# Quantised feed-forward: scaling moved to ScalarE, products redistributed, next x turned earlier

## The chip, the cores and the metric

The kernel runs on the 8 cores of one Trainium2 chip. Every core runs the same program and writes the output of one of the 8 batches. The metric is the device time of the slowest core in microseconds (us), and the median of three runs is given. The profiler's page is of one execution, on its slowest core (core 0).

## The reference, cut to what matters

Two decoder layers, each with self-attention, cross-attention and a feed-forward; x has 8 batches of 512 tokens with 256 features. The change touches the feed-forward of the first layer only:

```python
def _act_fake_quant(x, clip_factor):
    scale = jax.nn.sigmoid(clip_factor) * jnp.max(jnp.abs(x)) / QMAX
    return jnp.clip(_ste_round(x / scale), -QMAX - 1.0, QMAX) * scale
xq = _act_fake_quant(x, clip_x[0])                      # x: layer-normed, 8 x 512 x 256
gate = jnp.einsum('bsh,ih->bsi', xq, _weight_fake_quant(w_gate))   # 704 hidden units
up = jnp.einsum('bsh,ih->bsi', xq, _weight_fake_quant(w_up))
h = _act_fake_quant(jax.nn.silu(gate) * up, clip_down[0])
return jnp.einsum('bsi,hi->bsh', h, _weight_fake_quant(w_down))
```

The scale of `h` needs the largest |h| over all 8 batches. So each core computes `h` for all batches and keeps the maxima, and only its own batch, which comes last, goes through the last product.

## The kernel before, in words

The stages follow one another with a barrier between them: layer-0 mixing, `quantised_ffn`, the core's own batch through the second layer's attentions (`own_batch`), and `fp4_ffn`. Only `quantised_ffn` (L1253) and its set-up (L1578) change.

`quantised_ffn` has a loop of 8 turns, one for each batch b. The 704 hidden units lie in FT = 6 tiles of 128 (the last has 64). Every engine runs its own list of instructions in the written order, and semaphores tie the lists together:

- x of a batch is scaled to (x - mean) * rq into `xs`. GpSimd does rows 0 and 1 with a subtraction and a multiplication (`scale_x`, L1336 and L1339; two batches ahead, after its second tile), VectorE rows 2 and 3 with one instruction each (L1374).
- VectorE rounds and clips in two instructions (`round_x`, L1378 into `xs` and L1383 into `xq`), for batch b + 1, in turn b behind tile 0.
- TensorE transposes `xq` in 8 pieces (`turn_x`, L1430) behind tile TURN_AFTER of turn b. The matmuls of later tiles stand behind it in its list. ScalarE copies the result out (`copy_xqt`, L1462) behind tile COPY_AFTER.
- TensorE computes each tile's gate and up with two matmuls each (L1448). There are PRODUCTS = 3 pairs of banks, so tile i waits until tile i - 3 has been read.
- ScalarE computes `gate` = silu (L1473) for every tile, into one of GATES = 3 buffers, and waits until tile i - 3's product has used it. For tiles in POOL_TILES it also copies `up` out of PSUM (L1479), since their product is made by GpSimd (L1349). The other tiles' products are made by VectorE straight from PSUM (L1390).
- VectorE reduces each tile of `h` to its largest |h| (`largest`, L1396), two tiles behind (MAXIMA_LAG), the last two of a turn at its end.
- SyncE meanwhile reorders the core's own x through DRAM and loads later weights. The own batch's `rq` is made by VectorE at the start of turn 5 (L1403).

Before the loop ScalarE's table for silu is loaded (L1484), and x of batches 0 and 1 is scaled.

Of the kernel before, what the change touches and what calls it, by code (L numbers as in the profile page):

```python
# [14 lines left out]
ALU = mybir.AluOpType  # L15
# [37 lines left out]
FR = [min(P, F - P * i) for i in range(FT)]  # L53
QMAX = 127.0

POOL_TILES = (0, 1, 3, 4)
DVE_TILES = tuple(i for i in range(FT) if i not in POOL_TILES)
GATES = 3

PRODUCTS = 3  # L60

POOL_ROWS = 2

SCALE_AFTER = 1
ROUND_AHEAD = 1

ROUND_AFTER, TURN_AFTER, COPY_AFTER = 0, 4, 4
MAXIMA_LAG = 2

ROUND = 1.5 * 2 ** 23  # L70
# [2 lines left out]
def at(start, n):  # L73

    return slice(start, start + n)
# [1177 lines left out]
def quantised_ffn(nc, ins, g):  # L1253
# [3 lines left out]
    with Stage(nc) as ctx:  # L1257
        def sb(name, shape, dt=F32):
            return ctx.enter_context(nc.sbuf_tensor(name, shape, dt))

        def sem(name, per=1):
            return Tally(owned(nc, ctx, name), per)
# [4 lines left out]
        sd = sb("sd", [P, D])  # L1267
        level = sb("level", [P, 2, 2])
        rq = sb("rq", [P, NX])
        peak_all = sb("peak_all", [P, 2])  # L1270
        peak_turned, level_done = sem("peak_turned"), sem("level_done")

        setup_quantised(nc, g, sw, sd, level, rq, peak_all, peak_turned, level_done)

        with ExitStack() as inner:
            ctx2 = inner
# [7 lines left out]
            gate = sb("gate", [P, GATES, S])  # L1284
            up = sb("up", [P, len(POOL_TILES), S])
            hmax = sb("hmax", [P, FT * B])
            scaled, dve_scaled = sem("scaled", 2), sem("dve_scaled", TT - POOL_ROWS)
            rounded = sem("rounded", 2)
            turned = sem("qturned", 1)
            xqt_done = sem("xqt_done", 1)  # L1290
# [34 lines left out]

            @block.gpsimd
            def _(pool):
                def scale_x(b, first=False):


                    if not first:
                        pool.wait_ge(rounded.sem, rounded.at(b - 1, 2))
                    if b == OWN:
                        pool.wait_ge(own_rq.sem, 1)
                    rows, tiles = xs[:, 0:POOL_ROWS, :], at(b * TT, POOL_ROWS)
                    pool.tensor_tensor(rows, x[:, tiles, :], mean_rstd[:, tiles, 0].unsqueeze(2).broadcast_to([P, POOL_ROWS, D]),  # L1336
                                       ALU.subtract).then_inc(scaled.sem, 1)
                    pool.wait_ge(scaled.sem, scaled.at(b, 1))
                    pool.tensor_tensor(rows, rows, rq[:, tiles].unsqueeze(2).broadcast_to([P, POOL_ROWS, D]), ALU.mult)\  # L1339
                        .then_inc(scaled.sem, 1)  # L1340

                def multiply(b, n, first=False):

                    i = POOL_TILES[n]

                    pool.wait_ge(up_copied.sem, up_copied.at(b, n + 1))
                    if not first:
                        pool.wait_ge(hmax_done.sem, hmax_done.at(b - 1, i + 1))
                    pool.tensor_tensor(h[:, i, :], up[:, n, :], gate[:, i % GATES, :], ALU.mult).then_inc(pool_h.sem, 1)  # L1349

                def turn(b, first=False, last=False):

                    for n in range(len(POOL_TILES)):
                        multiply(b, n, first)
                        if n == SCALE_AFTER and b + 2 < B:
                            scale_x(b + 2)

                pool.memset(h[FR[-1]:P, FT - 1, :], 0.0).then_inc(h_padded.sem, 1)
                pool.wait_ge(h_padded.sem, 1)
                scale_x(0, first=True)  # L1360
                scale_x(1)
                pipelined(pool, turn)

            @block.vector
            def _(dve):
                def round_x(b):

                    if b:
                        dve.wait_ge(rounded.sem, rounded.at(b - 1, 2))
                    if b == OWN:  # L1370
                        dve.wait_ge(own_rq.sem, 1)
                    for t in range(POOL_ROWS, TT):
                        n = b * TT + t
                        dve.tensor_scalar(xs[:, t, :], x[:, n, :], mean_rstd[:, n, 0:1], rq[:, n:n + 1], ALU.subtract, ALU.mult)\  # L1374
                           .then_inc(dve_scaled.sem, 1)
                    dve.wait_ge(dve_scaled.sem, dve_scaled.at(b + 1, 0))
                    dve.wait_ge(scaled.sem, scaled.at(b, 2))
                    dve.tensor_scalar(xs[:, :, :], xs[:, :, :], ROUND, ROUND + QMAX, ALU.add, ALU.min).then_inc(rounded.sem, 1)  # L1378
                    dve.wait_ge(rounded.sem, rounded.at(b, 1))

                    if b:
                        dve.wait_ge(turned.sem, turned.at(b - 1, 1))
                    dve.tensor_scalar(xq[:, :, :], xs[:, :, :], ROUND - QMAX - 1, ROUND, ALU.max, ALU.subtract).then_inc(rounded.sem, 1)  # L1383

                def multiply(b, i):

                    n = FR[i]
                    dve.wait_ge(up_done.sem, up_done.at(b, i + 1))
                    dve.wait_ge(silu_done.sem, silu_done.at(b, i + 1))
                    dve.scalar_tensor_tensor(h[0:n, i, :], pb[3 + 2 * (i % PRODUCTS)][0:n, :], sw[0:n, 1, i:i + 1],  # L1390
                                             gate[0:n, i % GATES, :], ALU.mult, ALU.mult).then_inc(dve_h.sem, 1)

                def largest(b, i):

                    dve.wait_ge(*hidden(b, i))
                    dve.tensor_reduce(hmax[0:FR[i], FT * b + i:FT * b + i + 1], h[0:FR[i], i, :], AX.X, ALU.max,  # L1396
                                      apply_absolute_value=True).then_inc(hmax_done.sem, 1)

                def turn(b, first=False, last=False):

                    if b == OWN - 2:
                        dve.wait_ge(own_read.sem, 16 * 2)
                        dve.tensor_scalar(rq[:, own_tiles], mean_rstd[:, own_tiles, 1], level[:, 0, 1:2], None, ALU.mult)\  # L1403
                           .then_inc(own_rq.sem, 1)
                    for i in range(FT):
                        if i in DVE_TILES:
                            multiply(b, i)
                        if i >= MAXIMA_LAG:
                            largest(b, i - MAXIMA_LAG)
                        if i == ROUND_AFTER and b + ROUND_AHEAD < B:  # L1410
                            round_x(b + ROUND_AHEAD)
                    for i in range(FT - MAXIMA_LAG, FT):
                        largest(b, i)

                dve.memset(hmax[:, :], 0.0).then_inc(padded.sem, 1)
                dve.wait_ge(padded.sem, 1)
                round_x(0)
                pipelined(dve, turn)
                dve.wait_ge(hmax_done.sem, hmax_done.at(B, 0))
                dve.tensor_reduce(peak[:, 1:2], hmax[:, :], AX.X, ALU.max).then_inc(peak_done.sem, 1)  # L1420
                dve.wait_ge(peak_done.sem, 1)
# [34 lines left out]

            @block.scalar
            def _(act):
                def copy_xqt(b):

                    act.wait_ge(turned.sem, turned.at(b, 1))
                    act.activation(xqt[:, b % 2, :, :], pb[0][:, :].bitcast(BF16).rearrange("p (k n) -> p k n", k=KT), ACT.Copy)\  # L1462
                       .then_inc(xqt_done.sem, 1)

                def turn(b, first=False, last=False):

                    for i in range(FT):
# [7 lines left out]
                        if i in POOL_TILES:  # L1475
                            act.wait_ge(up_done.sem, up_done.at(b, i + 1))
                            if not first:
                                act.wait_ge(pool_h.sem, pool_h.at(b - 1, POOL_TILES.index(i) + 1))
                            act.activation(up[0:n, POOL_TILES.index(i), :], pb[3 + 2 * (i % PRODUCTS)][0:n, :], ACT.Copy,  # L1479
                                           scale=sw[0:n, 1, i:i + 1]).then_inc(up_copied.sem, 1)  # L1480
                        if i == COPY_AFTER and not last:
                            copy_xqt(b + 1)

                act.activation(gate[:, 0, 0:1], ones[:, 0:1], ACT.Silu)  # L1484
                copy_xqt(0)
                pipelined(act, turn)

# [87 lines left out]
    dve.wait_ge(level_done.sem, 3 * n + 3)  # L1575


def setup_quantised(nc, g, sw, sd, level, rq, peak_all, peak_turned, level_done):  # L1578

    ident, ones, pb, mean_rstd = (g[k] for k in ("ident", "ones", "banks", "mean_rstd"))  # L1580
    with ExitStack() as ctx:
# [6 lines left out]
        w_scale = g["w_scale"]  # L1588
        diag = sb("diag", [P, KT, P])
        diag_done = sem("diag_done")  # L1590
        sd_done = sem("sd_done")
        block = ctx.enter_context(nc.Block())

        @block.vector
        def _(dve):
# [3 lines left out]

            dve.tensor_scalar(sw[:, :, :], w_scale[:, 0:2, :], level[:, 0, 0:1], None, ALU.mult)  # L1600
            others = at(0, OWN * TT)
            dve.tensor_scalar(rq[:, others], mean_rstd[:, others, 1], level[:, 0, 1:2], None, ALU.mult)
            dve.wait_ge(sd_done, 1)
            dve.tensor_copy(sd[:, :], pb[6][:, 0:D])

# [1075 lines left out]
```

## Time and profile before

| | |
|---|---|
| median of 3 runs | 750.64 us (750.3 to 751.53) |
| time of the profiled execution | 751.84 us |
| its span on the slowest core | 750.1 us (cores: 745.6 to 750.1) |
| mean granted TensorE clock, core 0 | 0.853 of full speed |
| window 425 to 500 us (the loop): PE busy | 56.67 us |
| the same window: VectorE busy | 62.19 us |
| the same window: ScalarE busy | 55.61 us |
| the same window: GpSimd busy | 53.62 us |

A timeline row gives start, duration, engine, line, operation, output and inputs, shapes and count; in brackets stands how long the engine was idle before it and which instruction ended that. Merged rows (x2, x3) give the time from the first start to the last end. ScalarE's and VectorE's instructions overlap a little with the next one, so the distance from start to start is shorter than a busy time.

### The profile page before, as it was taken

How to read it: one execution, taken by the hardware profiler on the slowest of the kernel's cores; microseconds unless marked ns; L12 is line 12 of the kernel's file. 1: busy time of each engine (PE TensorE's matmuls, PEld its weight loads, DVE VectorE, ACT ScalarE, POOL GpSimd, SP SyncE). 2: the span in 40 equal slices, each digit the busy share in tenths (PEclk: the TensorE clock that was granted, in tenths of full speed). 3: DMA queues.
4: the chain of work that ended last, by engine and by line, in shares of the span. 5: the costliest groups of instructions: out<-in, count | busy, mean ns of one | idle time of the engine just before them, and what ended most of it. 6: DMA issues, size and time to landing. Idle time of an engine off the chain costs nothing. (4 is left out here: it accounts for less than half of the span.)

```text
span 750.1 us, 9292 instructions; the slowest of 8 cores (745.6 to 750.1 us)
## 1 busy us (share of the span) xinstructions
PE 568.5 (76%) x3351; PEld 293.8 (39%) x3356; DVE 485.4 (65%) x990; ACT 247.3 (33%) x414; POOL 253.1 (34%) x265
## 2 busy tenths in 40 slices
PE   4596988897788889898754477757647999574596
PEld 4334443544345354545233233224311323343364
DVE  2504667878668767776877588878664571553673
ACT  0202525243151515233430387751301344211020
POOL 0300416153170715243451477834100262301241
PEclk9786999899799989899785598878855999879698
DMA  6600202003020201001000471000394000000000
GB/s 207 180 34 2 67 1 85 2 1 123 0 85 1 85 1 43 16 1 57 0 1 0 102 250 32 1 0 1 76 137 40 1 1 1 1 0 0 1 0 29
DMA packets 19781, 31.28 MB, mean 42 GB/s; under 512 B 4293, under 2 KB 12942, under 8 KB 19606
## 3 DMA queue, kind: packets, MB, share of 16 engines
q1 hardware_dynamic: 19734, 30.68, 15.5%
q8 instruction: 27, 0.44, 0.2%
q14 instruction: 20, 0.16, 0.1%
HBM read 28.00 MB, written 2.90 MB: 41 GB/s over the span
## 5 line engine op out<-in xcount | busy, mean ns | idle before, releaser
L443 POOL TENSOR_SCALAR_AFFINE_SELECT pt<-pt 128x1024 f32<-128x1024 f32 x64 | 69.4, 1106 | 202.5 <-ACT pt L526 202.3
L526 ACT ACTIVATE pt<-psum 128x1024 f32<-128x1024 f32 x64 | 61.9, 1018 | 67.4 <-PE psum L673 67.4
L609 PE MATMUL psum<-wckv,xt 128*128 128x512 f32 x128 | 75.4, 732 | 0.8 <-ACT xt L498 0.8
L883 DVE TENSOR_REDUCE top<-psum 128x8 f32<-128x264 f32 (+1 forms) x64 | 50.2, 823 | 33.4 <-PE psum L646 33.3
L1826 POOL TENSOR_SCALAR_AFFINE_SELECT d_pt<-d_pt 128x128 f32<-128x128 f32 (+1 forms) x48 | 23.1, 487 | 88.3 <-ACT d_pt L1899 88.2
L671 PE MATMUL psum<-qt,kpad 32*128 32x512 f32 x256 | 40.8, 710 | 13.0 <-ACT pt L526 13.0
L609 PEld LDWEIGHTS psum<-wckv,xt 128*128 128x128 f32 x128 | 38.3, 316 | 26.3 <-issue 18.5
L641 PE MATMUL psum<-kpad,qt 32*128 32x258 f32 (+3 forms) x512 | 31.6, 362 | 21.3 <-DVE top L883 16.1
L2145 DVE TENSOR_REDUCE d_top<-psum 128x1 f32<-128x384 f32 (+3 forms) x44 | 27.4, 641 | 27.5 <-PE psum L1962 26.9
L1349 POOL TENSOR_TENSOR h<-up,gate 128x512 f32<-128x512 f32 x32 | 41.1, 1303 | 10.4 <-ACT up L1479 5.4
L1999 PE MATMUL psum<-d_pt,d_v 128*32 128x512 f32 (+3 forms) x128 | 43.5, 449 | 0.9 <-ACT d_nd L1856 0.5
L2001 PE MATMUL psum<-d_pt,pick 128*32 128x512 f32 (+3 forms) x128 | 43.5, 450 | 0.0
L695 PE MATMUL psum<-pt,v 128*32 128x512 f32 x256 | 38.1, 671 | 3.3 <-POOL pt L443 3.2
L1899 ACT ACTIVATE d_pt<-psum 128x512 f32<-128x512 f32 (+1 forms) x48 | 24.6, 526 | 35.1 <-PE psum L1982 35.0
L1473 ACT ACTIVATE gate<-psum,sw 128x512 f32<-128x512 f32 (+1 forms) x48 | 32.4, 692 | 9.4 <-PE psum L1448 5.5
L1448 PE MATMUL psum<-xqt,q_wg 128*128 128x512 bf16 (+1 forms) x93 | 32.4, 431 | 4.0 <-ACT xqt L1462 2.2
L1448 PE MATMUL psum<-xqt,q_weight 128*128 128x512 bf16 (+1 forms) x94 | 32.6, 432 | 0.1
L1396 DVE TENSOR_REDUCE hmax<-h 128x1 f32<-128x512 f32 (+1 forms) x48 | 30.2, 675 | 3.7 <-POOL h L1349 3.6
L641 PEld LDWEIGHTS psum<-kpad,qt 32*128 32x128 f32 x512 | 18.6, 198 | 35.2 <-DVE top L883 26.0
L913 DVE STREAM_TRANSPOSE nt<-psum 128x512 f32<-128x512 f32 x32 | 22.7, 710 | 14.7 <-PE psum L695 14.7
L729 PE MATMUL psum<-wvo,ctx_t 128*128 128x256 f32 x128 | 31.8, 391 | 0.0
L617 PE MATMUL psum<-xt,wq 128*128 128x512 f32 x64 | 29.5, 604 | 0.0
(345 smaller groups left out, 1174.6 us busy)
## 6 DMA issues: line engine op xcount, KB each, us to landing
xin<-in_x SPq DMA_DIRECT2D x8, 512.0 KB, 6.2
ctx_t<-in_ctx_t SPq DMA_DIRECT2D x8, 512.0 KB, 4.7
xres<-in_x_mirrored SPq DMA_DIRECT2D x8, 512.0 KB, 3.9
parts_dram<-d_part SPq DMA_DIRECT2D x2, 768.0 KB, 7.5
d_qs<-parts_dram SPq DMA_DIRECT2D x12, 128.0 KB, 6.6
d_ks<-parts_dram SPq DMA_DIRECT2D x12, 128.0 KB, 7.2
rot<-in_rot SPq DMA_DIRECT2D x1, 1024.0 KB, 12.3
raw_weight<-in_l0f_down SPq DMA_DIRECT2D x1, 704.0 KB, 6.1
```

The lines of the kernel that those rows point to most:

```text
L443: pool.affine_select(out=p, in_=p, pattern=[[0, 2], [1, S]], compare_op=ALU.is_ge, fill=0.0, base=1, channel_multiplier=-CF).then_inc(mask ...
L526: act.activation(pt[:, n % 2, 2 * i:2 * i + 2, :], quad[:, 2 * i:2 * i + 2, :], ACT.Exp, scale=D ** -0.5)\
L609: last = pe.matmul(KV[:, :], xt[:, k, i:i + CF * (NC - 1) + 1:CF], wckv[:, i, k, :], start=i == 0 and k == 0, stop=i == CF - 1 and k == KT ...
L641: pe.matmul(scores_of(r, t), qt[group(r), b % 2, f, P * t:P * (t + 1)], kpad[group(r), b % 2, f, :, 0:nk], start=t == tiles[0], stop=False ...
L671: pe.matmul(quad[:, r, :], kpad[group(r), b % 2, f, e, 0:NC], qt[group(r), b % 2, f, :], start=True, stop=False)
L695: last = pe.matmul(PV[group(r), :], v[:, b % 2, 8 * f + 2 * r + e, :], pt[:, n % 2, r, :], start=True, stop=True)
L883: last = dve.tensor_reduce(top[:, t, :, 2 * f:2 * f + 2], quad[:, :, OFF[t]:OFF[t] + 2 * nk].rearrange("p r (e k) -> p r e k", e=2), AX.X, ...
L1349: pool.tensor_tensor(h[:, i, :], up[:, n, :], gate[:, i % GATES, :], ALU.mult).then_inc(pool_h.sem, 1)
L1448: done = pe.matmul(pb[j + 2 * (i % PRODUCTS)][0:n, :], w[:, k, P * i:P * i + n], xqt[:, b % 2, k, :], start=k == 0, stop=k == KT - 1)
L1473: act.activation(gate[0:n, i % GATES, :], pb[2 + 2 * (i % PRODUCTS)][0:n, :], ACT.Silu, scale=sw[0:n, 0, i:i + 1])\
L1999: pe.matmul(pb[5 + s][c:c + 32, q0:S], v[:, kt, DV1 * head:DV1 * (head + 1)], p, start=j == 0, stop=j == 2, skip_group_check=True)
L2001: last = pe.matmul(pb[7][cd:cd + 32, q0:S], pick[:, s, :], p, start=j == 0 and s == 0, stop=j == 2 and s == 1, skip_group_check=True)
```

## The change

Tiles 1 and 4 of `h` are multiplied by GpSimd, tiles 0, 2, 3 and 5 by VectorE (before: 0, 1, 3, 4 and 2, 5). All four rows of x are scaled by ScalarE, with four activations of the form scale * x + bias, whose bias is a new buffer `x_shift` = -mean * rq; in turn b they stand for batch b + 2 between tile 4 and tile 5. Turning x is moved from behind tile 4 to behind tile 2, copying it from tile 4 to tile 3. Before the loop ScalarE scales batches 0 and 1, and only then copies the turned batch 0.

```diff
-POOL_TILES = (0, 1, 3, 4)
+POOL_TILES = (1, 4)
-POOL_ROWS = 2
-SCALE_AFTER = 1
+SCALE_AFTER = 4
-ROUND_AFTER, TURN_AFTER, COPY_AFTER = 0, 4, 4
+ROUND_AFTER, TURN_AFTER, COPY_AFTER = 0, 2, 3
...
             @block.gpsimd
-                def scale_x(b, first=False):
-                    if not first:
-                        pool.wait_ge(rounded.sem, rounded.at(b - 1, 2))
...
-                        if n == SCALE_AFTER and b + 2 < B:
-                            scale_x(b + 2)
...
-                scale_x(0, first=True)
-                scale_x(1)
             @block.vector
                 def round_x(b):
...
-                    for t in range(POOL_ROWS, TT):
-                        n = b * TT + t
-                        dve.tensor_scalar(xs[:, t, :], x[:, n, :], mean_rstd[:, n, 0:1], rq[:, n:n + 1], ALU.subtract, ALU.mult)\
-                           .then_inc(dve_scaled.sem, 1)
-                    dve.wait_ge(dve_scaled.sem, dve_scaled.at(b + 1, 0))
-                    dve.wait_ge(scaled.sem, scaled.at(b, 2))
+                    dve.wait_ge(scaled.sem, scaled.at(b, 1))
                     dve.tensor_scalar(xs[:, :, :], xs[:, :, :], ROUND, ROUND + QMAX, ALU.add, ALU.min).then_inc(rounded.sem, 1)
...
                 def multiply(b, i):
...
+                    if b:
+                        dve.wait_ge(hmax_done.sem, hmax_done.at(b - 1, i + 1))
...
                     if b == OWN - 2:
...
+                        dve.wait_ge(own_rq.sem, 1)
+                        dve.scalar_tensor_tensor(x_shift[:, own_tiles], mean_rstd[:, own_tiles, 0], -1.0, rq[:, own_tiles],
+                                                 ALU.mult, ALU.mult).then_inc(own_rq.sem, 1)
...
             @block.scalar
+                def scale_x(b):
+                    if b:
+                        act.wait_ge(rounded.sem, rounded.at(b - 1, 2))
+                    if b == OWN:
+                        act.wait_ge(own_rq.sem, 2)
+                    for t in range(TT):
+                        n = b * TT + t
+                        last = act.activation(xs[:, t, :], x[:, n, :], ACT.Identity, bias=x_shift[:, n:n + 1], scale=rq[:, n:n + 1])
+                    last.then_inc(scaled.sem, 1)
...
+                        if i == SCALE_AFTER and b + 2 < B:
+                            scale_x(b + 2)
                         if i == COPY_AFTER and not last:
                             copy_xqt(b + 1)
...
                 act.activation(gate[:, 0, 0:1], ones[:, 0:1], ACT.Silu)
+                scale_x(0)
+                scale_x(1)
                 copy_xqt(0)
```

The set-up makes `x_shift` for the other seven batches with one VectorE instruction behind `rq` (L1602).

## Rows read from the trace of the kernel before

**Rows 1.** Waits in the window 425 to 500: us in total, times, longest.

```profile
POOL xs L1336 <- DVE xq L1383: 8.8, 5, 2.0
```

**Rows 2.** Timeline of turn 3, all engines (start, duration, engine, line).

```profile
455.66 1.69 DVE L1374 TENSOR_SCALAR xs<-x,mean_rstd,rq 128x256 f32<-128x256 f32 x2
455.74 1.27 ACT L1473 ACTIVATE gate<-psum,sw 128x512 f32<-128x512 f32 x2
457.38 0.69 DVE L1378 TENSOR_SCALAR xs<-xs 128x1024 f32<-128x1024 f32 x1
458.11 0.69 DVE L1383 TENSOR_SCALAR xq<-xs 128x1024 bf16<-128x1024 f32 x1
458.71 0.74 DVE L1390 SCALAR_TENSOR_TENSOR h<-psum,sw,gate 128x512 f32<-128x512 f32 x1
458.86 0.62 PE L1430 MATMUL psum<-ident,xq 128*128 128x128 bf16 x8 [1.29 <-DVE xq L1383]
458.88 1.04 POOL L1336 TENSOR_TENSOR xs<-x,mean_rstd 128x512 f32<-128x512 f32 x1 [1.69 <-DVE xq L1383]
459.38 1.86 DVE L1396 TENSOR_REDUCE hmax<-h 128x1 f32<-128x512 f32 x3
459.51 1.02 ACT L1462 ACTIVATE xqt<-psum 128x1024 bf16<-128x1024 bf16 x1 [0.77 <-PE psum L1430]
...
460.43 0.67 ACT L1473 ACTIVATE gate<-psum,sw 64x512 f32<-64x512 f32 x1
...
460.99 2.50 POOL L1349 TENSOR_TENSOR h<-up,gate 128x512 f32<-128x512 f32 x2
...
463.52 1.27 DVE L1396 TENSOR_REDUCE hmax<-h 128x1 f32<-128x512 f32 x2 [0.54 <-POOL h L1349]
...
464.72 1.68 DVE L1374 TENSOR_SCALAR xs<-x,mean_rstd,rq 128x256 f32<-128x256 f32 x2
```

**Rows 3.** Timeline, ScalarE, in layer-0 mixing.

```profile
125.09 2.08 ACT L491 ACTIVATE xh<-xin,shift,rstd 128x256 f32<-128x256 f32 x4 [1.34 <-DVE shift L868]
127.07 1.91 ACT L526 ACTIVATE pt<-psum 128x1024 f32<-128x1024 f32 x2
```

**Rows 4.** Timeline, a gate on TensorE and the silu that waits for it.

```profile
434.43 0.60 PE L1448 MATMUL psum<-xqt,q_wg 128*128 128x512 bf16 x2 [0.70 <-ACT xqt L1462]
...
435.07 0.69 ACT L1473 ACTIVATE gate<-psum,sw 128x512 f32<-128x512 f32 x1 [0.15 <-PE psum L1448]
```

**Rows 5.** Timeline, TensorE in turn 4: transposes, then tile 5.

```profile
467.91 1.00 PE L1430 MATMUL psum<-ident,xq 128*128 128x128 bf16 x8 [1.97 <-DVE xq L1383]
...
468.84 1.06 PE L1448 MATMUL psum<-xqt,q_wg 128*64 128x512 bf16 x2
...
469.70 1.06 PE L1448 MATMUL psum<-xqt,q_weight 128*64 128x512 bf16 x2
```

**Rows 6.** Windows: us, busy (instructions) of PE, PEld, DVE, ACT, POOL; PEclk; DMA; GB/s.

```profile
459.00:460.00 1.00, 0.96 (x11) 0.58 (x10) 1.00 (x3) 0.49 (x1) 0.92 (x2) 1.00 0.17 11
468.00:469.00 1.00, 1.00 (x9) 0.80 (x10) 1.00 (x2) 0.05 (x1) 0.97 (x1) 0.50 0.00 0
```

**Rows 7.** Timeline, ScalarE at the start of the loop.

```profile
418.40 1.28 ACT L1484 ACT_TABLE_LOAD   x1 [16.04 <-PEq L1581]
...
424.19 1.02 ACT L1462 ACTIVATE xqt<-psum 128x1024 bf16<-128x1024 bf16 x1 [4.29 <-PE psum L1430]
...
427.20 0.69 ACT L1479 ACTIVATE up<-psum,sw 128x512 f32<-128x512 f32 x1 [0.17 <-PE psum L1448]
```

**Rows 8.** Timeline, VectorE, first instruction of turn 5.

```profile
473.76 0.54 DVE L1403 TENSOR_SCALAR rq<-mean_rstd,level 128x4 f32<-128x4 f32 x1
```

**Rows 9.** Timeline, the last maxima of the loop.

```profile
498.15 1.86 DVE L1396 TENSOR_REDUCE hmax<-h 128x1 f32<-128x512 f32 x3
```

**Rows 10.** Timeline, GpSimd and VectorE in turn 6.

```profile
485.50 3.33 POOL L1349 TENSOR_TENSOR h<-up,gate 128x512 f32<-128x512 f32 x2 [0.34 <-ACT up L1479]
...
486.07 1.63 DVE L1383 TENSOR_SCALAR xq<-xs 128x1024 bf16<-128x1024 f32 x1
```

More of the change, by code:

```diff
@@ L1269, in quantised_ffn @@
         rq = sb("rq", [P, NX])
+        x_shift = sb("x_shift", [P, NX])
         peak_all = sb("peak_all", [P, 2])
         peak_turned, level_done = sem("peak_turned"), sem("level_done")
-        setup_quantised(nc, g, sw, sd, level, rq, peak_all, peak_turned, level_done)
+        setup_quantised(nc, g, sw, sd, level, rq, x_shift, peak_all, peak_turned, level_done)
         with ExitStack() as inner:
@@ L1286, in quantised_ffn @@
             hmax = sb("hmax", [P, FT * B])
-            scaled, dve_scaled = sem("scaled", 2), sem("dve_scaled", TT - POOL_ROWS)
+            scaled = sem("scaled")
             rounded = sem("rounded", 2)
@@ L1327, in _ @@
             def _(pool):
-                def scale_x(b, first=False):
-                    if not first:
-                        pool.wait_ge(rounded.sem, rounded.at(b - 1, 2))
[L1333 to L1340, printed above, removed]
                 def multiply(b, n, first=False):
@@ L1366, in round_x @@
                 def round_x(b):
[L1368 to L1371, printed above, removed]
-                    for t in range(POOL_ROWS, TT):
-                        n = b * TT + t
-                        dve.tensor_scalar(xs[:, t, :], x[:, n, :], mean_rstd[:, n, 0:1], rq[:, n:n + 1], ALU.subtract, ALU.mult)\
-                           .then_inc(dve_scaled.sem, 1)
-                    dve.wait_ge(dve_scaled.sem, dve_scaled.at(b + 1, 0))
-                    dve.wait_ge(scaled.sem, scaled.at(b, 2))
+                    dve.wait_ge(scaled.sem, scaled.at(b, 1))
                     dve.tensor_scalar(xs[:, :, :], xs[:, :, :], ROUND, ROUND + QMAX, ALU.add, ALU.min).then_inc(rounded.sem, 1)
@@ L1575, in level_steps, with setup_quantised @@
     dve.wait_ge(level_done.sem, 3 * n + 3)
-def setup_quantised(nc, g, sw, sd, level, rq, peak_all, peak_turned, level_done):
+def setup_quantised(nc, g, sw, sd, level, rq, x_shift, peak_all, peak_turned, level_done):
     ident, ones, pb, mean_rstd = (g[k] for k in ("ident", "ones", "banks", "mean_rstd"))
@@ L1590, in setup_quantised @@
         diag_done = sem("diag_done")
-        sd_done = sem("sd_done")
+        sd_done, rq_done = sem("sd_done"), sem("rq_done")
         block = ctx.enter_context(nc.Block())
@@ L1601, in _ @@
             others = at(0, OWN * TT)
-            dve.tensor_scalar(rq[:, others], mean_rstd[:, others, 1], level[:, 0, 1:2], None, ALU.mult)
+            dve.tensor_scalar(rq[:, others], mean_rstd[:, others, 1], level[:, 0, 1:2], None, ALU.mult).then_inc(rq_done, 1)
+            dve.wait_ge(rq_done, 1)
+            dve.scalar_tensor_tensor(x_shift[:, others], mean_rstd[:, others, 0], -1.0, rq[:, others], ALU.mult, ALU.mult)
             dve.wait_ge(sd_done, 1)
```

## The prediction, written before the changed kernel was timed

> **What bounds the kernel now.** I read the spans of the cores, then the windows of the loop, its waits, and last the timeline of one turn, where the reader is to follow which instruction starts as soon as which other ends. Only the loop of `quantised_ffn` changes, and a barrier stands on each side, so its length moves the whole time one to one. No engine is full there (the table above: VectorE 62.19 of 75 us, TensorE 56.67). The waits show GpSimd's scaling waiting for VectorE's rounding [rows 1]. The timeline closes that into a ring [rows 2]: VectorE scales at 455.66, rounds at 457.38 and 458.11, which releases GpSimd at 458.88; GpSimd scales twice and multiplies tiles 3 and 4 from 460.99 on for 2.50; VectorE's maxima of tiles 4 and 5 start at 463.52 as soon as the product is there; and at 464.72 VectorE scales again. One turn is 464.72 - 455.66 = 9.06 us. ScalarE has slack in it.
>
> **The change part by part.** GpSimd's scaling goes, and with it the old ring: nothing now makes GpSimd wait for the rounding. The question is what ring comes instead, so I walk one turn from the start of VectorE's product of tile 0 (call it 0) with start-to-start distances.
>
> VectorE: product 459.38 - 458.71 = 0.67, first rounding 458.11 - 457.38 = 0.73, and the transposes start 458.86 - 458.11 = 0.75 after the second rounding's start [rows 2]. So TensorE can turn x at 0.67 + 0.73 + 0.75 = 2.15. Tile 3's matmuls now stand behind the transposes. These last 0.62, but are pipelined with what follows; the next matmuls started 0.65 behind, themselves waiting for a product; I take 0.55, bounds 0.46 and 0.65. Gate of tile 3 starts at 2.70. Its silu starts 435.07 - 434.43 = 0.64 later [rows 4]: 3.34.
>
> ScalarE's list from there, in its fixed order: silu 3, copy of x, silu 4, up 4, four scalings, silu 5. A silu or up occupies 1.27 - 0.69 = 0.58 and the copy 460.43 - 459.51 = 0.92 [rows 2]. The scaling has its own form in an earlier stage: four activations 128x256 with bias and scale from SBUF took 127.07 - 125.09 = 1.98 until the next instruction started [rows 3]. So: copy at 3.92, silu 4 at 4.84, up 4 at 5.42, scalings at 6.00, silu 5 at 7.98. The product of tile 5 needs that silu: 0.69 busy plus 0.06 to release, as from 458.11 to 458.86 [rows 2], so it starts at 8.73. VectorE meanwhile is through with its products 2 and 3 and maxima 0 to 2 at 3.34 + 0.75 + 0.67 + 2 x 0.59 = 5.94 (a maximum occupies (1.86 - 0.69) / 2 = 0.59 [rows 2]) and stands still for 2.8 us, because maxima 3, 4, 5 and the next turn's product 0 are all queued behind product 5. They take 0.67 + 3 x 0.59 = 2.44, and the next turn starts at **11.17** against 9.06 now. The next silu 0 is ready long before (ScalarE is free at 8.56), and the matmuls of the next tiles 0 and 1 are too. So the loop gains the old ring's end and pays with a longer one, of which the four scalings are 1.98.
>
> The other edits. VectorE's two scalings of x go, two products of 0.67 come; neither matters in a ring that leaves it idle. Its new wait for the last turn's maximum is met by its own order. GpSimd has two products in a turn instead of four and is free. Turn 6 has no scaling (b + 2 is past the end): 11.17 - 1.98 = 9.19. Turn 7 has none, no rounding, transposes or copy: product 0 is read at 0.80, silu 3 starts at 1.44, gate 4 is ready at 2.30, then silu, up, silu at 2.30, 2.88, 3.46; product 5 at 4.21, end at 4.21 + 0.67 + 1.18 + 0.69 = 6.75. In turn 5 `rq` of the own batch and now `x_shift` too stand ahead of product 0: 0.54 [rows 8] and one more small one of the order of half of that, together 0.75. In the set-up the same small instruction is hidden by the wait for a matmul's sum or costs up to 0.2, which I leave in the range. SyncE's DMAs are not moved past anything.
>
> Start. The table load ends at 418.40 + 1.28 = 419.68 [rows 7]; behind it is a silu of one column, for which I take 0.2, so 419.88. Four scalings 2.08, roundings 0.73 + 0.69, releases 0.06 each: the scaling of batch 1 starts at 423.48 and takes 1.98, and only then comes the copy, at 425.46 instead of 424.19 [rows 7]: 1.27 late. Product 0 of turn 0 needs up 0, ready at 427.20 now [rows 7], so 428.47. TensorE is at its low level here: a pair of matmuls takes 469.70 - 468.84 = 0.86 there [rows 5], a tile 1.72, and tiles 0 to 2, from 424.19 + 1.02 + 0.06 + 1.27 = 426.54 on, end at 431.70, where 2.15 after product 0 would be 430.62: 1.08 more.
>
> Sum with TensorE at its high level from turn 1 on: 428.47 + 11.17 + 1.08 + 5 x 11.17 + 0.75 + 9.19 + 6.75 = 513.26. Now the last maximum ends at 498.15 + 1.86 = 500.01 [rows 9]. That is +13.2 us.
>
> **TensorE's clock.** The granted clock has two levels, 1.0 (2.4 GHz) and 0.5 (1.2 GHz). There are six stretches behind transposes in turns 1 to 6: in four the clock fell to 0.5, in two (the one at 459 among them) it did not [rows 6]; the four were those in which TensorE had stood still for 1.97 us or more ahead of the transposes, as the 1.97 of turn 4 [rows 5], and the two had 1.83 and 1.29, the latter at 458.86 [rows 2]. In the new ring TensorE stops after tile 1 of the next turn at about 7.0, waits for product 5 until 9.5, does tile 2 in 0.86 and stops again until 11.17 + 2.15 = 13.3. So it has two gaps of 2.5 and 2.9 with little between. At the low level the transposes take 468.84 - 467.91 = 0.93 [rows 5] instead of 0.55 and a gate 0.43 more, which puts silu 3 at 4.15; silu 4 must wait for gate 4 at 5.87 and up 4 for its matmuls at 6.73 instead of 5.42: 1.31 a turn, between 0 and that. I take 0.95, nearer to the upper end because the gaps are longer than in the rows that fell: 6 x 0.95 = 5.7. Total **+18.9 us**. The profiled execution, 751.84, would be 770.7; the median stands 1.2 below it, so 750.64 + 18.9 = 769.5.
>
> The Trainium skill (TensorE: Matmul & The Clock Gate, "HAM oscillation — how this bites in real kernels") says that a loop which waits between short bursts of matmuls throttles TensorE again in every round, so that each burst starts at half rate. The trace agrees in four rounds of six.
>
> GpSimd's product of tile 1 can come to lie beside VectorE's rounding. The up of tile 1 ends at 10.49, the product at about 11.76, the rounding starts at 11.84: just apart. In turn 6 a rounding beside a product took 1.63 instead of 0.69, and two products 3.33 instead of 2.50 [rows 10]. I take 0, bounds 0 and 0.94 a turn. By the skill (SBUF — State Buffer, on the shared port pair) whichever of the two starts first holds the port for its whole instruction; by that an overlap of 0.1 would cost 0.1 and no more.
>
> **The rivals.**
> *A, the clock falls in every turn and stays low up to the loop's end.* Then every turn 1 to 6 pays 1.31 (7.9) and turn 7 1.9: 13.2 + 9.8 = +23.0, 773.6. For it speak the long gaps; against it that busy stretches of some 3.5 us brought the clock back in the rows' kernel. It is also what the skill's rule gives.
> *B, the clock stays high.* +13.2, 763.8. For it, two of six rounds.
> *C, faster: VectorE sets the pace.* Its work in a turn is 4 x 0.67 + 6 x 0.59 + 0.73 + 0.61 = 7.56, and if silu 5 were done before 5.9, turns would be that long: 428.47 + 1.1 + 7 x 7.56 + 0.75 + 6.75 = 490.0, so -10.0, 740.6. It decides only if the scalings run while ScalarE is otherwise idle; but they stand ahead of silu 5 in its list, and silu 3 cannot be early since its matmuls stand behind the transposes.
> *D, no change: the scalings cost nothing in the ring.* Turns of 9.19: 13.2 - 6 x 1.98 = +1.3, 752.0. For it speaks that ScalarE is not the fullest engine, against it the fixed order.
> *E, a table load on each change between Identity and silu.* 1.28 [rows 7] twice in six turns is 15.4, and more at the start: about 787. Against it: Identity and the next function stand side by side with no load between [rows 3].
>
> **How the numbers follow.** Chances: forecast 0.44, A 0.21, B 0.24, C 0.04, D 0.05, E 0.02. Range 759.5 to 775.0: its low end is B less 0.6 a turn for shorter steps in the chain, its high end A plus the set-up's instruction and a few overlaps with GpSimd. What a measurement here tells from no change is 0.2% (1.5 us). Faster is C, 0.04; D lies at that bound and I split it, 0.03 to no change; slower 0.93.
>
> **What would show it.** In the profile after: turns 1 to 5 of 11 to 12.5 us from product 0 to product 0, and turn 6 two less; VectorE idle 2.8 us ahead of product 5, released by silu of tile 5 right behind four scalings of 1.98; TensorE idle twice a turn; in the stretch behind the transposes a granted clock of 0.5 in most turns. Wrong would be the forecast if silu 5 waited for TensorE or came before 5.9, if scalings took under 1 us, or if tile 3's matmuls ran ahead of the transposes.

## The result, and the profile after

The changed kernel takes 772.75 us (772.06 to 773.5) against 750.76 us before, a ratio of 1.0292 with a 95% interval of 1.0274 to 1.031: **22.0 us slower**. 769.5 had been predicted, in a range of 759.5 to 775. The profiled execution took 772.46 us, with a span of 770.7 us on its slowest core, now core 3, and a mean granted clock of 0.835 there.

Where the time went is read in three pieces. The first and the last VectorE instruction of the loop bound it. These are the rows of the slowest core, of the kernel before (core 0) and then of the one after (core 3):

```profile
418.48 0.10 DVE L1415 MEMSET hmax<- 128x48 f32 x1 [0.34 <-PEq L1581]
...
500.04 0.20 DVE L1420 TENSOR_REDUCE peak<-hmax 128x1 f32<-128x48 f32 x1
```

```profile
418.64 0.10 DVE L1392 MEMSET hmax<- 128x48 f32 x1 [0.35 <-PEq L1573]
...
519.34 0.20 DVE L1397 TENSOR_REDUCE peak<-hmax 128x1 f32<-128x48 f32 x1
```

The loop took 81.56 us and takes 100.70. On all eight cores it lies between 81.40 and 81.65 before and between 100.52 and 100.74 after, which makes its length the best measure of all that follows. So +19.1 of the span's +20.6 arise in the loop, 0.2 ahead of it, and 1.3 behind it. Behind the loop seven of the eight cores agree in either kernel (249.7 to 249.9 us from the loop's last instruction on before, 251.1 to 251.2 after); the eighth is 3.3 us shorter before and 2.4 after, which was not explained. The rest of the 22.0 is scatter between executions.

One turn of the loop after, all engines (turn 1, from product 0 to product 0; it answers to [rows 2]):

```profile
440.08 0.73 DVE L1364 SCALAR_TENSOR_TENSOR h<-psum,sw,gate 128x512 f32<-128x512 f32 x1
...
440.74 0.68 DVE L1350 TENSOR_SCALAR xs<-xs 128x1024 f32<-128x1024 f32 x1
441.45 0.69 DVE L1355 TENSOR_SCALAR xq<-xs 128x1024 bf16<-128x1024 f32 x1
...
442.19 1.03 PE L1407 MATMUL psum<-ident,xq 128*128 128x128 bf16 x8 [2.73 <-DVE xq L1355]
...
443.02 1.06 PE L1425 MATMUL psum<-xqt,q_wg 128*128 128x512 bf16 x2
...
444.12 0.69 ACT L1461 ACTIVATE gate<-psum,sw 128x512 f32<-128x512 f32 x1 [4.30 <-PE psum L1425]
444.71 1.02 ACT L1450 ACTIVATE xqt<-psum 128x1024 bf16<-128x1024 bf16 x1
...
446.68 0.69 ACT L1467 ACTIVATE up<-psum,sw 128x512 f32<-128x512 f32 x1 [0.17 <-PE psum L1425]
...
447.27 2.06 ACT L1444 ACTIVATE xs<-x,x_shift,rq 128x256 f32<-128x256 f32 x4
...
449.23 1.82 ACT L1461 ACTIVATE gate<-psum,sw 64x512 f32<-64x512 f32 x3
...
449.99 0.74 DVE L1364 SCALAR_TENSOR_TENSOR h<-psum,sw,gate 64x512 f32<-64x512 f32 x1 [3.08 <-PE psum L1425]
...
450.66 1.85 DVE L1370 TENSOR_REDUCE hmax<-h 128x1 f32<-128x512 f32 x3
...
452.44 0.73 DVE L1364 SCALAR_TENSOR_TENSOR h<-psum,sw,gate 128x512 f32<-128x512 f32 x1
```

The reader is to see the ring of the prediction, step behind step: product 0, two roundings, transposes 2.11 us after product 0, tile 3's gate, silu 3, the copy, up 4, four scalings in 1.96 us, silu 5, product 5, three maxima, the next product 0 at 12.36. VectorE stands still for 3.08 us ahead of product 5. The row puts that wait down to TensorE; but the silu of tile 5, the first of the three in the row of 449.23, takes 0.67 as in [rows 2], so it ended at 449.90, 0.09 ahead of the product. A wait for two semaphores names only one; the times tell which came last.

What differs behind the loop is the clock. These windows lie around the loop's end and in the 20 us from 11.5 us behind it, before (core 3, whose loop ended at 499.49) and after (core 3, 519.34), in the columns of [rows 6]:

```profile
498.00:506.00 8.00, 2.35 (x9) 1.15 (x10) 6.12 (x15) 3.41 (x4) 0.00 (x0) 0.51 0.00 1
506.00:514.00 8.00, 5.87 (x20) 2.57 (x19) 5.91 (x19) 1.49 (x2) 0.55 (x2) 0.71 0.01 3
...
511.00:531.00 20.00, 16.07 (x47) 8.74 (x48) 14.34 (x20) 6.18 (x11) 11.35 (x7) 0.91 0.00 1
```

```profile
518.00:526.00 8.00, 2.85 (x12) 1.44 (x12) 6.47 (x16) 3.42 (x4) 0.00 (x0) 0.58 0.00 0
526.00:534.00 8.00, 5.89 (x18) 2.66 (x17) 5.51 (x17) 1.49 (x2) 0.36 (x2) 0.50 0.01 3
...
530.80:550.80 20.00, 16.33 (x39) 9.18 (x40) 12.78 (x17) 4.47 (x7) 11.36 (x7) 0.69 0.01 2
```

In both kernels TensorE is nearly idle around the loop's end and falls to its lower level (1.2 GHz). The same code, with the same busy time, is then granted 0.71 in the one and 0.50 in the other, and in the longer window 0.91 and 0.69. On cores 0, 4 and 7 of the kernel before that window has 0.83, on all eight of the changed one 0.69 or 0.70. That the 1.3 us are the price of this difference is the likely reading, as the code is the same; no run here isolates it.

**What disturbed the totals.** In the runs that follow, pairs of cores often ran the dense attention behind the loop at a granted clock of 0.81 instead of 1.0, which lengthens their span by 11 to 14 us (runs of the kernel before have such pairs too), so the experiments are compared by the length of the loop, which lies ahead of it.

### The profile page after: what moved, and what is told of

Its sections match the earlier page's. It is cut to its first block and busy times, and to the rows that moved or that the text cites. A ratio compares the mean times of both kernels' runs of the same rounds, so it can differ in the third digit from the quotient of the medians.

```text
span 770.7 us, 9264 instructions; the slowest of 8 cores (765.7 to 770.7 us)
## 1 busy us (share of the span) xinstructions
PE 580.0 (75%) x3356; PEld 298.6 (39%) x3356; DVE 480.9 (62%) x992; ACT 253.8 (33%) x430; POOL 212.9 (28%) x233
## 5 line engine op out<-in xcount | busy, mean ns | idle before, releaser
L1364 DVE SCALAR_TENSOR_TENSOR h<-psum,sw,gate 128x512 f32<-128x512 f32 (+1 forms) x32 | 23.7, 744 | 34.8 <-PE psum L1425 30.4
L1820 POOL TENSOR_SCALAR_AFFINE_SELECT d_pt<-d_pt 128x128 f32<-128x128 f32 (+1 forms) x48 | 19.9, 418 | 92.1 <-ACT d_pt L1893 92.1
L1425 PE MATMUL psum<-xqt,q_wg 128*128 128x512 bf16 (+1 forms) x96 | 36.5, 470 | 11.2 <-DVE h L1364 9.2
L1334 POOL TENSOR_TENSOR h<-up,gate 128x512 f32<-128x512 f32 x16 | 20.3, 1267 | 77.9 <-ACT up L1467 71.6
L1425 PE MATMUL psum<-xqt,q_weight 128*128 128x512 bf16 (+1 forms) x96 | 34.2, 443 | 0.0
```

The costliest lines, as they stand in the source:

```text
L1425: done = pe.matmul(pb[j + 2 * (i % PRODUCTS)][0:n, :], w[:, k, P * i:P * i + n], xqt[:, b % 2, k, :], start=k == 0, stop=k == KT - 1)
```

## The experiments

Loop lengths are of the profiled execution, on the core named by the rows or as the spread over the eight cores.

**1. The scalings behind silu 5.**

```diff
-SCALE_AFTER = 4
+SCALE_AFTER = 5
```

> The changed kernel with one edit: the four scalings stand behind silu 5 instead of ahead of it. Theory (the ring through ScalarE): silu 5 and so product 5 come 1.98 us earlier; the next silu 0 then waits for the scalings and takes 0.1 of it back. A turn shrinks by about 1.86 us in six turns, 11 us: about 761.6 us; if the gap of TensorE that closes keeps its clock high too, up to 7.9 more, 754. In the trace VectorE's wait ahead of product 5 is under 1.5 us. Rival (ScalarE's total work, or TensorE at half clock, sets the pace and not the order): within 2 us of 772.75.

Measured: 775.47 us in total, where 761.6 had been expected, with all eight cores of the profiled execution at 0.81 behind the loop (undisturbed pairs in two other executions had spans of 761.1 to 764.6); the loop 94.28 to 94.38 us, 6.2 less than the change's 100.6, where 11 or more had been expected. Part of what was won is lost in a place that had been left at 0 in the prediction. One turn of it, GpSimd and VectorE:

```profile
449.69 1.33 POOL L1334 TENSOR_TENSOR h<-up,gate 128x512 f32<-128x512 f32 x1 [2.96 <-ACT up L1467]
449.94 1.64 DVE L1355 TENSOR_SCALAR xq<-xs 128x1024 bf16<-128x1024 f32 x1
```

The turns are shorter, the rounding now meets GpSimd's product of tile 1, and the second rounding takes 1.64 instead of 0.69. The turn that shows it best is turn 0, whose rounding still took 0.69: it went from 11.5 to 9.6 us, the whole 1.86, while turns 1 to 5, with a rounding of 1.63 or 1.64, became only 0.9 shorter on average. The scalings were in the ring; a new delay of 0.95 a turn took over half of their 1.86.

**2. Turning and copying behind tile 4.**

```diff
-ROUND_AFTER, TURN_AFTER, COPY_AFTER = 0, 2, 3
+ROUND_AFTER, TURN_AFTER, COPY_AFTER = 0, 4, 4
```

> The changed kernel with one edit: turning and copying x stand behind tile 4 again, as before the change; the scalings stay ahead of silu 5. Theory (the ring begins with the transposes ahead of tile 3): silu 3 comes at 1.4 us after product 0 instead of 3.3 to 4.2, product 5 at 7.1, the turn is 9.55 us and TensorE has only short gaps, so its clock stays at 1.0: about 757 us. Rival (only the scalings cost): the turn stays near 11 to 12 us, 770 us.

Measured: 769.06 us, where 757 had been expected, with three of four pairs at 0.81 behind the loop; the loop 87.6 to 88.3 us, 12.5 less than the change's. The rival (turns of 11 to 12) is out: turns 1 to 3 take 9.95 to 9.97, turns 4 and 5 10.7 to 10.8. The size was 3 us too hopeful, and two steps of it failed. The clock did not stay at 1.0: the loop's mean is 0.83 to 0.85 against 0.77 in the change. And a rounding beside GpSimd's product takes longer in five of the eight turns, as here in turn 2 (core 3):

```profile
448.92 1.27 POOL L1334 TENSOR_TENSOR h<-up,gate 128x512 f32<-128x512 f32 x1 [5.20 <-ACT up L1467]
449.00 1.74 DVE L1350 TENSOR_SCALAR xs<-xs 128x1024 f32<-128x1024 f32 x1
```

**3. Both.** The two diffs above together.

> Both edits: turning and copying behind tile 4, scalings behind silu 5; products and ScalarE's scaling stay as the change made them. Theory: no list is then held up by another for long; product 5 comes at 5.1 us, VectorE is busy all the time (7.56 us of work) and the next product 0 waits 0.1 for its silu: turns of 7.7 us, loop of 73 us against 81.55 before, 743 to 744 us, faster than both. Rival (ScalarE's added work is too much at any place, or VectorE and ScalarE wait for each other in turns): turns of 9 us or more, 750 us or above.

Measured: 759.11 us, which is 8.4 slower than the kernel before and not the 743 to 744 expected, with nearly every pair at 0.81 behind the loop (undisturbed pairs in seven other executions had spans of 743.3 to 747.0, against 745.6 to 750.1 before); the loop 77.23 to 77.35, shorter than in the kernel before by 4.2 us, but 4 us longer than expected. Turns 1 to 3 and 6 are 8.47 to 8.49 where 7.7 had been worked out. Two instructions of these turns show it, GpSimd's product of tile 1 and the roundings:

```profile
455.84 1.85 POOL L1334 TENSOR_TENSOR h<-up,gate 128x512 f32<-128x512 f32 x1 [3.90 <-ACT up L1467]
455.89 0.67 DVE L1350 TENSOR_SCALAR xs<-xs 128x1024 f32<-128x1024 f32 x1
...
456.60 1.64 DVE L1355 TENSOR_SCALAR xq<-xs 128x1024 bf16<-128x1024 f32 x1
```

The product takes 1.85 instead of 1.27, the first rounding its usual 0.67, the second 1.64. That is how it would look if one engine held a shared port for a whole instruction: the first rounding holds up the product by 0.6, and then the product holds up the second rounding by 0.95. The Trainium skill (SBUF — State Buffer, "SBUF: two separate sides") describes such a lock between VectorE and GpSimd, held by whichever instruction started first. In experiment 2 the trace agrees: the product starts 0.08 ahead of the first rounding, keeps its 1.27, and the rounding takes 1.74. Here the product's record starts 0.05 ahead and yet the first rounding is not held up, so the records are too coarse to tell which was first. The prediction had drawn from the rule that an overlap of 0.1 costs 0.1. That holds where a rounding starts in the last 0.1 of a product. Where a product starts just ahead of the roundings or beside the first one, one of the two pays most of a product.

**4. One scaling instead of four** (rows 1 to 3 of batches 2 to 7 are not scaled).

```diff
-                    for t in range(TT):
+                    for t in range(TT if b < 2 else 1):
```

> The changed kernel, but for batches 2 to 7 ScalarE scales only the first of the four rows of x (the other three are left out, so h of these batches is not the reference's). Everything else keeps its place. Theory (the four scalings stand whole in the ring ahead of silu 5): 3 x 0.495 = 1.48 us less in six turns, the loop 8.9 us shorter, 91.7 us instead of 100.6, and up to 7.9 more if the gap of TensorE that closes keeps its clock up. Rival (silu 5 waits for something else, so the scalings are hidden): the loop stays within 1 us of 100.6. What comes behind the loop took 250 to 251 us with a granted clock of 1.0 in the dense attention stage and 261 with 0.81, so the total is 763 or 774 by the theory.

Measured: 771.35 us in total, with two pairs at 0.81 behind the loop (the kernel before, run beside it, came out at 760.9 with such pairs too); the loop 90.60 to 90.76, 9.95 less than the change's. So the scalings lie on the path with their whole length, 3 x 0.495 in six turns. The remaining 1.0 goes with the clock, whose mean in the loop is 0.80 against 0.77.

**5. TensorE kept busy in its gaps.** The changed kernel, with matmuls that nobody reads:

```diff
+                        warm = 0 if first or last else 5 if i == 1 else 7 if i == 2 else 0
+                        for _ in range(warm):
+                            pe.matmul(pb[1][:, :], wg[:, 0, 0:P], xqt[:, b % 2, 0, :], start=True, stop=True)
                         if i == TURN_AFTER and not last:
                             turn_x(b + 1)
```

> The changed kernel with matmuls that nobody reads, into a free bank, in turns 1 to 6: five behind tile 1 and seven behind tile 2, where TensorE otherwise stands still. Theory (half clock behind the transposes costs 1.3 us a turn): granted clock 1.0 there, transposes 0.62 instead of 1.03, turns 1 to 5 of 11.2 instead of 12.2: 764 to 766 us. Rival (the clock costs nothing because ScalarE's list decides): turns unchanged, 772 us, or longer where the added matmuls are in the way.

Measured: 763.26 us; the loop 93.16 to 93.36, 7.4 less, and from the start of its last instruction 248.5 us to the end instead of 251.4 (slowest cores). All transposes but the very first take 0.61 or 0.62, and product 0 follows product 0 in 11.02 us (from 441.18 to 452.20), where the prediction had 11.17 for a high clock. So the clock is worth 7.4 us in the loop. Behind the loop, where the edit adds nothing, TensorE falls to its lower level as in the change, but from 24 to 31 us behind the loop's end it is granted 1.00 where the change has 0.50, and nearly 3 us are gained.

**6. The tiles alone.** The kernel before, with VectorE multiplying four tiles and GpSimd two:

```diff
-POOL_TILES = (0, 1, 3, 4)
+POOL_TILES = (1, 4)
```

(and the wait of `multiply` for the maximum of the turn before).

> The kernel before with one part of the change alone: GpSimd multiplies tiles 1 and 4, VectorE the other four (with the wait for last turn's maximum). Scaling on GpSimd and VectorE and the turning behind tile 4 stay. Theory: the old ring loses GpSimd's two products, VectorE's list of 8.3 us (9.2 if the rounding meets GpSimd's product of tile 1) sets the turn: the loop between 76 and 82 us against 81.55, 746 to 751 us. Rival (GpSimd's scaling still closes a ring): the loop stays at 81.5 or grows.

Measured: **744.28 us (743.7 to 748.24)**, faster than both kernels. The ratio, 0.9843 (0.9754 to 0.9933), is flattered by pairs at 0.81 in the runs of the kernel before that stand beside it; against the 750.76 us above it is 0.991, 6.5 us. The loop takes 75.91 to 75.98 us, 5.6 less than before. Its turn, VectorE and GpSimd:

```profile
451.90 1.26 POOL L1349 TENSOR_TENSOR h<-up,gate 128x512 f32<-128x512 f32 x1 [0.70 <-ACT up L1481]
452.46 0.73 DVE L1392 SCALAR_TENSOR_TENSOR h<-psum,sw,gate 128x512 f32<-128x512 f32 x1
453.11 0.72 DVE L1374 TENSOR_SCALAR xs<-x,mean_rstd,rq 128x256 f32<-128x256 f32 x2
...
454.59 0.69 DVE L1383 TENSOR_SCALAR xq<-xs 128x1024 bf16<-128x1024 f32 x1
...
460.74 0.73 DVE L1392 SCALAR_TENSOR_TENSOR h<-psum,sw,gate 128x512 f32<-128x512 f32 x1
```

460.74 - 452.46 = 8.28 us, VectorE's own work without a gap (worked out beforehand as 8.3); its turns 2, 3, 5 and 6 take this long. The two scalings take 0.72 together, where beside GpSimd's products they took 1.69 in [rows 2]: GpSimd's product of tile 1 is over at 453.16, just as they start.

**7. The pair of experiment 3, and the rounding later.** `ROUND_AFTER, TURN_AFTER, COPY_AFTER = 2, 4, 4` and `SCALE_AFTER = 5`.

> Both edits of the earlier pair (scalings behind silu 5, turning and copying behind tile 4) and the rounding of the next x behind tile 2's product and the first maximum instead of behind product 0, so that GpSimd's product of tile 1 no longer lies beside it. Theory (the second rounding, 1.65 us beside GpSimd's product, waits 0.95 for the shared port in each turn): the second rounding takes 0.69 again, turns of 7.6 to 8.0 us instead of 8.47, the loop 72 to 74.5 us instead of 77.3. Rival (the slow rounding is hidden, or the later transposes hold up tile 5): the loop stays at 77 or grows. In total 743 to 746 us if the dense attention stage behind it is granted 1.0, 754 to 757 if it is granted 0.81 as with the pair.

Measured: 765.51 us; the loop 83.44 to 83.65, where 72 to 74.5 had been expected: the rival came true. The rounding is down to 0.69, but TensorE now waits 1.74 us for it ahead of the transposes and tile 5 stands behind them; a turn takes 9.33.

**8. Three rows on GpSimd.** The tiles-only kernel with `POOL_ROWS = 3`.

> The tiles-only kernel (75.97 us of loop, turns of 8.28), with GpSimd scaling three rows of x and VectorE one, instead of two and two. Theory (VectorE's list alone sets its turn): 0.36 us less in seven turns, the loop 73.5 us, 742 us. Rival (GpSimd's longer scaling delays its product of tile 1 into VectorE's scaling and rounding, and these wait for the shared port): turns of 8.3 to 9 us, the loop 76 to 81 us, 744 to 749 us.

Measured: 744.38 us; the loop 75.70 to 75.92, some 0.2 less than with two rows, where 73.5 had been expected. Turns of 7.96 and 8.24 alternate, but for turns 0, 1 and 4; in those of 8.24 the single scaling, 0.4 long by itself, takes 0.67 or 0.68 beside GpSimd's product, and in turn 1 it takes 1.05. So the rival's mechanism is there, but it makes up only about half of the 2.3 us missing to 73.5 (1.25 on core 2); the rest was not told apart.

**9. The pair of experiment 3, and GpSimd with tile 4 alone.** `POOL_TILES = (4,)`.

> The pair (scalings behind silu 5, turning and copying behind tile 4), with tile 1 multiplied by VectorE too, so that GpSimd has tile 4 alone. VectorE gets 0.67 us more to do in each turn. Theory (beside GpSimd's product of tile 1 the second rounding takes 1.65 instead of 0.69, 0.95 of every turn): the rounding takes 0.69 again and the turn is 8.2 to 8.3 us instead of 8.47, the loop 75.5 to 76.5 us instead of 77.3. Rival (VectorE's work sets the turn and the slow rounding is hidden in a wait): the turn grows by 0.67 to 9.1, the loop to 82.

Measured: 761.36 us; the loop 81.61 to 81.87, so the expectation failed. The rival named the length (82) but not the reason: the rounding takes 0.69 again. Turns with a high clock are 8.7 to 8.8, 0.3 above 8.47, where 0.67 of work came and 0.95 of waiting went. Of the missing 0.6, 0.43 is a new wait of VectorE ahead of product 5: tile 4's matmuls wait for VectorE's product of tile 1 (TensorE idle for 0.95), which now stands behind the roundings, and silus 4 and 5 stand behind them. The last 0.2 was not told apart. In three turns the clock fell as well: transposes of 1.06, a wait of 1.09 to 1.43, turns of 9.4 to 9.8.

**10. The tiles, and x turned early.** The kernel of experiment 6 with `ROUND_AFTER, TURN_AFTER, COPY_AFTER = 0, 2, 3`; scaling stays on GpSimd and VectorE.

> The tiles-only kernel (75.97 us of loop, turns of 8.28) with a second part of the change: x turned behind tile 2 and copied behind tile 3. Scaling stays on GpSimd and VectorE. Theory (the transposes ahead of tile 3 put silu 3 and all behind it on the path from the rounding): product 0, scaling, two roundings, transposes at 2.90, silu 3 at 4.09, silu 5 at 6.75, product 5 at 7.5, the turn 9.9 us with a high clock and 11.2 with a low one behind the transposes: the loop 87 to 95 us, 756 to 764 us. Rival (only ScalarE's scalings cost, the earlier turning is harmless or helps): the loop 76 us or less, 744 us.

Measured: 774.9 us; the loop 95.4 to 96.4, **19.5 more than the tiles alone** and just outside the 87 to 95 expected. Its turn:

```profile
447.33 0.74 DVE L1392 SCALAR_TENSOR_TENSOR h<-psum,sw,gate 128x512 f32<-128x512 f32 x1
447.65 1.31 POOL L1349 TENSOR_TENSOR h<-up,gate 128x512 f32<-128x512 f32 x1
447.99 1.44 DVE L1374 TENSOR_SCALAR xs<-x,mean_rstd,rq 128x256 f32<-128x256 f32 x2
...
450.95 1.03 PE L1432 MATMUL psum<-ident,xq 128*128 128x128 bf16 x8 [3.91 <-DVE xq L1383]
...
452.87 0.69 ACT L1475 ACTIVATE gate<-psum,sw 128x512 f32<-128x512 f32 x1 [5.24 <-PE psum L1450]
```

TensorE stands for 3.91 us ahead of the transposes and ScalarE for 5.24 us ahead of silu 3, though ScalarE has no scaling to do. Two things ride on this: the granted clock in the loop is 0.78 to 0.80 instead of 0.92, and in four turns VectorE's scalings take 1.44 beside GpSimd's product instead of 0.72. So the 19.5 us are the whole effect of the earlier turning, not the order of the lists alone.

The parts of the change by the length of the loop:

| kernel | loop, us |
|---|---|
| before | 81.55 |
| tiles alone (6) | 75.97 |
| tiles and early turning (10) | 95.5 |
| the whole change | 100.6 |
| the change, late turning (2) | 88.1 |
| the change, scalings last (1) | 94.3 |
| the change, both (3) | 77.3 |

## Why the prediction was right, point by point

- *The old ring goes.* Right: moving the products alone gains 5.6 us (experiment 6). The prediction never priced the products' move alone and so did not see that this part of the change makes the kernel faster.
- *The start.* Copy at 425.46 expected, 425.57 measured; product 0 at 428.47 expected, 428.55 measured.
- *The transposes ahead of tile 3 begin the new ring.* Right: early turning costs 19.5 us when added to the tiles and gives 12.5 back when taken from the whole, more than the 6.2 of the scalings' place.
- *Four scalings ahead of silu 5, 1.98 a turn.* They measured 1.96; taking three of four away gave 9.95 us against the 8.9 worked out. Right.
- *11.17 a turn and +13.2 in all with a high clock.* Experiment 5 shows this kernel at a high clock: 11.02 a turn, and a loop 11.7 longer than before. The sum was 1.5 too high, half of it in turn 0 (11.53 for 12.25).
- *The clock, 0.95 a turn, 5.7 in all.* Too small: experiment 5 puts it at 7.4. Turns 1 to 5 measured 12.36, 12.02, 12.37, 11.86 (12.54 less the 0.68 for `rq` and `x_shift`, put at 0.75) and 12.19, a mean of 12.16, which is 1.14 above the 11.02; turn 6 is 1.76 above experiment 5's (10.81 and 9.05). So it is partly luck that the loop came out at +19.1 for +18.9: one term was 1.5 too high and the other 1.7 too low. Both gaps of TensorE are there, but the one ahead of tile 2 is 0.8 to 1.6 us and not 2.5.
- *Rivals A and B.* The transposes took 1.03 or 1.04 in all six turns, behind a gap of 2.73 or 3.43 us. So rival A had the fall right in every turn, its 7.9 us for turns 1 to 6 is nearer to the 7.4 than the forecast's 5.7, and its total of 773.6 is nearer to the 772.75 than 769.5. By the rule of the Trainium skill (TensorE: Matmul & The Clock Gate, "HAM oscillation — how this bites in real kernels") the trace agrees in all six. What A had wrong is that the clock stays low up to the loop's end: it came back in each turn, in turn 2, for one, during tile 4. Rival B is shown wrong, and experiment 5, at 763.26 us, shows what it would have looked like.
- *Turns 6 and 7.* 10.81 against 10.14, 6.93 against 6.75; these 0.9 us and the 0.7 of turn 0 nearly cancel.
- *The step that failed:* "its length moves the whole time one to one". The loop grew by 19.1, near the forecast's 18.9, but the unchanged code behind it took 1.3 more, with more of it at the low clock. It is not that one loop leaves TensorE idle at its end and another does not: the kernel before, the change and experiment 5 are all nearly idle there, and all fall. When the clock comes back and falls again behind the loop differs between them, and experiment 5 takes 2.9 less than the change there. The two terms above, the high-clock sum and the clock's price, were mis-sized as well, in opposite directions.
- *C, D and E.* VectorE did not set the pace, though it does in experiment 6. D (no change) is out by experiment 4. The only table load stands at the loop's start, as before, so E is out.
- *GpSimd beside the rounding, put at 0.* Right for this kernel: the product of tile 1 runs from 439.33 for 1.26 and the rounding starts at 440.74. But the margin was 0.15 us, and what lay behind it, up to 0.95 a turn, spoiled the expectations of experiments 1, 2 and 3.

## What to carry to other kernels

With engines that work off lists in order, follow one turn of the loop from list to list before moving anything: an instruction ahead of a late consumer costs its whole length even on an engine with time to spare (ScalarE is busy for 64 of the loop's 100.7 us), and a producer moved "earlier" (here the transposes) puts all that stands behind it in the list under its own wait. Price each part of a change by itself; here one part gained 5.6 us, and the other two together cost 25. And compare variants by the length of the stage that was changed, core by core, when totals scatter.

## What the runs showed of the hardware that was not expected

- Between 1.0 and 0.5 the granted clock has a value of 0.81. In the traces it stands in most of the dense attention, some 100 us in all, from 34 to 40 us behind the loop on, in pairs of cores (0 and 1, 2 and 3, and so on). In other executions, of the kernel before as well, spans 11 us longer at a lower mean clock in such pairs point to the same. In the profiled execution of experiment 2, core 4 and core 3 had loops of 88.08 and 88.11 us, but took 246.8 and 260.8 us behind them. Their windows in that stage, core 4 and then core 3:

```profile
590.00:610.00 20.00, 19.84 (x135) 6.66 (x133) 13.49 (x22) 7.93 (x16) 5.98 (x14) 1.00 0.01 2
...
590.00:610.00 20.00, 20.00 (x114) 6.40 (x114) 9.16 (x16) 6.10 (x12) 3.86 (x12) 0.81 0.00 1
```

The Trainium skill (TensorE: Matmul & The Clock Gate, the note on the peak-current limiter in Part 1) has the whole die at 13/16 of the clock, which is 0.81, once a third core of it runs dense matmuls. The value agrees; the rest does not, as here single pairs had it while the other pair of the die did not, and whole executions went without. Why experiments 1 and 3 met it in nearly every pair and experiments 6 and 8 in none of their nine runs stays open.
- Matmuls whose result nobody reads made the changed kernel 9.5 us faster (763.26 against 772.75): they add work and no result, and what they change is the clock (0.94 in the loop instead of 0.77).
- What a collision between VectorE's roundings and GpSimd's product costs can hang on a few hundredths of a microsecond in their starts. With the product 0.08 ahead, the first rounding took 1.74 instead of 0.68 and the product its usual 1.27 (experiment 2). With it 0.05 ahead, the first rounding took 0.67, the product 1.85 and the second rounding 1.64 (experiment 3).
